# An attention and mixture-of-experts kernel on Trainium2: zeroed rows in place of fills, scatters spread over slots, later weight splits and another last stage

### What does this kernel compute?

```python
x = L0_attn_x                                   # (4, 512, 128) float32
x = x + layernorm(encoder_block(layernorm(x)))  # attention, NB_HEADS = 16
xf = layernorm(x).reshape(-1, 128)
xn = layernorm(xf) * ln_scale + ln_bias
probs = softmax(xn @ gate_w.T)                  # 8 experts
tk_probs, tk_idx = top_k(probs, 2)
tk_probs = tk_probs / (sum(tk_probs) + EPS)
w = sum(tk_probs[..., None] * onehot(tk_idx), axis=1)
out = swiglu(xf, sWg, sWu, sWd)                 # the shared expert
for e in range(8):
    out = out + w[:, e:e+1] * swiglu(xf, Wg[e], Wu[e], Wd[e])
x = x + layernorm(out)
```

### Which lines change?

- The gate logits leave the shared bank by a plain copy one slot earlier; the scale by 1/sigma, which GpSimd's power gives, is applied afterwards in SBUF. The power stands ahead of the weight split in GpSimd's order.
- GpSimd splits the weights of five experts (the shared one and 0 to 3), one in 16 slots in place of one in 8. The other four are split by ScalarE (high part) and VectorE (low part) in the steps of the shared expert.
- The two scatters of each of the pair's two tiles go to four slots (60, 65, 68, 73; nearer for the last pairs) in place of two and two at slots 60 and 62.
- All rows of xsD that a scatter may hit or a block may read are written with zeros during the attention slots, one DMA for each pair of tiles. The eight fills, whose addresses needed the final counts, are gone. A row's target is now the larger of the number stored in it and a dump row of its own block, one small VectorE operation for each block.
- The block table stands on 39 partitions in place of along one.
- The wait ahead of a block's load is on its buffer's transpose and target, with 6 buffers in place of 9. The last slots are dealt out in half steps.
- The last stage goes in five groups (4, 4, 4, 2, 2 tiles) in place of four, and ScalarE normalises in place of VectorE.

```diff
-ROUTE_AT = dict(square=45, spread=46, guard=47, root=48, logits=49, scaled=50, shifted=51, top=52, place=53, number=54,
-                chosen=55, rank=57, counted=57, picked=58, running=59, row=59, send0=60, send1=62)
-ROUTE_END = dict(square=44, spread=44, guard=44, root=45, logits=48, scaled=49, shifted=49, top=49, place=49, number=49,
-                 chosen=49, rank=50, picked=51, row=51, send0=52, send1=52)
+ROUTE_AT = dict(square=45, spread=46, guard=47, root=48, logits=49, taken=50, scaled=51, shifted=51, top=52, place=53, number=54,
+                chosen=55, rank=57, counted=57, picked=58, running=59, row=59, send0=60, send1=65, send2=68, send3=73)
+ROUTE_END = dict(square=44, spread=44, guard=44, root=45, logits=48, taken=49, scaled=49, shifted=49, top=49, place=49, number=49,
+                 chosen=49, rank=50, picked=51, row=51, send0=52, send1=52, send2=52, send3=52)
+ROUTE_LATE = dict(ROUTE_AT, send1=62, send2=64, send3=66)
 REGION = NT * P + P
 NB = 2 * NT + NE - 1
 XROWS = NE * REGION + NB * P
+EARLY = (NE, 0, 1, 2, 3)
+LATE = (4, 5, 6, 7)
+FINAL = ((0, 4), (4, 8), (8, 12), (12, 14), (14, 16))
 ROW = D + 1
 TAIL_STEPS = 12
-XG, YB = 9, 4
...
-            def raw_weights(e):
-                if e >= 2:
-                    sp.wait_ge(s_wl_done, e - 1)
-                sp.dma_start(wraw[:, e % 2], wexp[:, e]).then_inc(wraw_in[e % 2], 16)
+            def raw_weights(n):
+                if 2 <= n <= len(EARLY) + 1:
+                    sp.wait_ge(s_wl_done, n - 1)
+                if n >= len(EARLY) + 2:
+                    sp.wait_ge(s_late_lo, n - len(EARLY) - 1)
+                sp.dma_start(wraw[:, n % 2], wexp[:, (EARLY + LATE)[n]]).then_inc(wraw_in[n % 2], 16)
+
+            def zero_rows(u):
+                if u == 0:
+                    sp.wait_ge(s_blank, 1)
+                else:
+                    sp.wait_ge(s_zero_w, 16 * u)
+                rows = bass.AP(tensor=xsD.tensor, offset=xsD.offset + u * 2 * P * ROW, ap=[[2 * ROW, P], [REGION * ROW, NE], [1, 2 * ROW]])
+                sp.dma_start(rows, zero[:].rearrange("p (o x) -> p o x", o=1).to_broadcast([P, NE, 2 * ROW])).then_inc(s_zero_w, 16)
+
+            def zero_rest():
+                rows = bass.AP(tensor=xsD.tensor, offset=xsD.offset + NT * P * ROW, ap=[[ROW, P], [REGION * ROW, NE], [1, ROW]])
+                sp.wait_ge(s_zero_w, 16 * PAIRS)
+                sp.dma_start(rows, zero[:, 0:ROW].rearrange("p (o x) -> p o x", o=1).to_broadcast([P, NE, ROW])).then_inc(s_zero_w, 16)
+                rows = bass.AP(tensor=xsD.tensor, offset=xsD.offset + NE * REGION * ROW, ap=[[ROW, P], [P * ROW, NE - 1], [1, ROW]])
+                sp.wait_ge(s_zero_w, 16 * PAIRS + 16)
+                sp.dma_start(rows, zero[:, 0:ROW].rearrange("p (o x) -> p o x", o=1).to_broadcast([P, NE - 1, ROW])).then_inc(s_zero_w, 16)
 
...
-                if s == 5:
-                    sp.wait_ge(s_blank, 3)
-                    rows = xsD[NE * REGION:NE * REGION + (NE - 1) * P].rearrange("(b p) d -> p b d", p=P)
-                    sp.dma_start(rows, idle).then_inc(s_fill_w, 16)
-                if s - 4 < NX:
-                    raw_weights(s - 4)
-
+                if s % 2 == 1 and 5 <= s <= 15:
+                    raw_weights((s - 3) // 2)
+                if s % 2 == 1 and 5 <= s < 5 + 2 * PAIRS:
+                    zero_rows((s - 5) // 2)
             step(NT + 2)
 
-            sp.wait_ge(s_fill, 2)
-            for e in range(NE):
-                first = sp.value_load(fill_row[0:1, e:e + 1], min_val=0, max_val=NE * REGION - P)
-                sp.dma_start(xsD[bass.ds(first, P), :], fill[:, e]).then_inc(s_fill_w, 16)
+            zero_rows(PAIRS - 1)
+            zero_rest()
+            for n in range(7, NX):
+                raw_weights(n)
+
             sp.wait_ge(s_map_done, 2)
-            sp.wait_ge(s_fill_w, 16 * (NE + 1))
+            sp.wait_ge(s_zero_w, 16 * (PAIRS + 2))
             for n in range(6):
                 sp.wait_ge(sent[n], 32 * len(range(n, NT, 6)))
             for b in range(NB):
                 if b >= XG:
-                    sp.wait_ge(y_out[(b - XG) % YB], 16 * ((b - XG) // YB + 1))
-                first = sp.value_load(row_int[0:1, b:b + 1], min_val=0, max_val=XROWS - P)
+                    sp.wait_ge(s_xt, b - XG + 1)
+                    sp.wait_ge(s_goal, b - XG + 1)
+                first = sp.value_load(row_int[b:b + 1, 0:1], min_val=0, max_val=XROWS - P)
                 sp.dma_start(xg[:, b % XG], xsD[bass.ds(first, P), :]).then_inc(xg_in[b % XG], 16)
...
-            for g in range(NG):
+            for n, (t0, t1) in enumerate(FINAL):
                 for c in range(2):
-                    rows = accD[c * NT * P + g * 4 * P:c * NT * P + (g + 1) * 4 * P].rearrange("(t p) d -> p t d", p=P)
-                    sp.dma_start(accS[:, c, 4 * g:4 * g + 4], rows).then_inc(acc_in[g], 16)
+                    rows = accD[NB * P + c * NT * P + t0 * P:NB * P + c * NT * P + t1 * P].rearrange("(t p) d -> p t d", p=P)
...
-                e, off = divmod(k - SPLIT_SLOT, 8)
-                if off == 0 and 0 <= e < NX:
-                    po.wait_ge(wraw_in[e % 2], 16 * (e // 2 + 1))
-                    po.tensor_copy(wx[:, e, 0, :], wraw[:, e % 2]).then_inc(s_wh_done, 1)
-                if off == 5 and 0 <= e < NX:
-                    po.wait_ge(s_wh_done, e + 1)
-                    po.tensor_tensor(wx[:, e, 1, :], wraw[:, e % 2], wx[:, e, 0, :].bitcast(F32), ALU.subtract).then_inc(s_wl_done, 1)
-
-            def send_rows(u, t):
+                n, off = divmod(k - SPLIT_SLOT, 16)
+                if off == 0 and 0 <= n < len(EARLY):
+                    po.wait_ge(wraw_in[n % 2], 16 * (n // 2 + 1))
+                    po.tensor_copy(wx[:, EARLY[n], 0, :], wraw[:, n % 2]).then_inc(s_wh_done, 1)
+                if off == 9 and 0 <= n < len(EARLY):
+                    po.wait_ge(s_wh_done, n + 1)
+                    po.tensor_tensor(wx[:, EARLY[n], 1, :], wraw[:, n % 2], wx[:, EARLY[n], 0, :].bitcast(F32), ALU.subtract).then_inc(s_wl_done, 1)
+
+            def send_rows(u, t, c):
 
                 po.wait_ge(s_dest, u + 1)
                 po.wait_ge(s_xf_done, t + 1)
                 po.wait_ge(s_id_done, t + 1)
-                for c in range(2):
-                    po.indirect_dma_start(xsD, bass.IndirectOffsetOnAxis(dest[:, u, 2 * (t % 2) + c:2 * (t % 2) + c + 1], 0),
-                                          xrow[:, t % 6, c, :], None).then_inc(sent[t % 6], 16)
+                po.wait_ge(s_zero_w, 16 * u + 16)
+                po.indirect_dma_start(xsD, bass.IndirectOffsetOnAxis(dest[:, u, 2 * (t % 2) + c:2 * (t % 2) + c + 1], 0),
+                                      xrow[:, t % 6, c, :], None).then_inc(sent[t % 6], 16)
...
 
             for b in range(NB):
+                po.wait_ge(s_goal, b + 1)
                 po.wait_ge(s_y_done, NT + b + 1)
-                po.indirect_dma_start(accD, bass.IndirectOffsetOnAxis(xg_i[:, b % XG, D:D + 1], 0), yb[:, b % YB], None).then_inc(y_out[b % YB], 16)
-
...
+            def rescale(n):
+                tiles, width = slice(*FINAL[n]), FINAL[n][1] - FINAL[n][0]
+                po.wait_ge(s_fin_st, 2 * n + 2)
+                po.tensor_tensor(rs4[:, tiles], ve4[:, tiles], mhalf[:, 0:width], ALU.pow).then_inc(s_fin_pw, 1)
+                po.wait_ge(s_fin_pw, n + 1)
+                po.tensor_tensor(nb4[:, tiles], negm[:, tiles], rs4[:, tiles], ALU.mult).then_inc(s_fin_nb, 1)
...
-                u = route_at(k, "scaled")
+                u = route_at(k, "taken")
                 if u is not None:
                     two = slice(2 * u, 2 * u + 2)
-                    ve.wait_ge(s_root, u + 1)
                     ve.wait_ge(s_lg_mm, u + 1)
-                    ve.tensor_tensor(lsh[:, two], m_ps[:, 384:400].rearrange("p (t e) -> p t e", t=2), each(tb[:, two], 2, NE),
-                                     ALU.mult).then_inc(s_lg_ev, 1)
+                    ve.tensor_copy(lsh[:, two], m_ps[:, 384:400].rearrange("p (t e) -> p t e", t=2)).then_inc(s_lg_ev, 1)
                 u = route_at(k, "picked")
...
+                u = route_at(k, "scaled")
+                if u is not None:
+                    two = slice(2 * u, 2 * u + 2)
+                    ve.wait_ge(s_root, u + 1)
+                    ve.wait_ge(s_lg_ev, u + 1)
+                    chained(ve.tensor_tensor(lsh[:, two], lsh[:, two], each(tb[:, two], 2, NE), ALU.mult))
...
                 ve.wait_ge(s_tab_in, 16)
...
-                ve.wait_ge(s_blank, 3)
-                ve.tensor_scalar(fill_row[:], m_ps[:, 432:432 + NE], place_p, None, ALU.add).then_inc(s_fill, 1)
-                ve.tensor_scalar(fill[:].bitcast(I32)[:, :, D], m_ps[:, 432:432 + NE], place_p, float(2 * NT * P), ALU.add, ALU.add).then_inc(s_fill, 1)
...
+                then(ve.tensor_scalar(past[here], end[here], place_p[here], None, ALU.is_le))
...
+            def late_low(n):
+                ve.wait_ge(s_late_hi, n + 1)
```

(126 more changed lines are left out.)

61 lines of the change are left out of this document (31 added, 30 removed).

### What did one profiled run look like?

The page is one execution under the profiler, slowest core; times in us unless marked ns, Lnnn a source line. Parts: engine busy times, 40 slices in busy tenths (PEclk is TensorE's granted clock), DMA queues, the critical chain, the costliest instruction groups (busy, mean ns, idle before and its releaser), DMA issues.

```text
span 454.0 us, 8476 instructions
## 1 busy us (share of the span) xinstructions
PE 345.0 (76%) x2507; PEld 161.7 (36%) x2507; DVE 313.6 (69%) x728; ACT 238.1 (52%) x486; POOL 214.6 (47%) x339
## 2 busy tenths in 40 slices
PE   5398688998998978798799888758736999996000
PEld 2142112222332323232223333447625887785000
DVE  3779667686999879868768851344663777776593
ACT  3445256676877758647657787523213455554000
POOL 5253000033675757837835566482620555555043
PEclk9779689996999989969759996896896999999555
DMA  6889853275644525514522222100022222231611
GB/s 163 174 201 231 259 121 81 46 230 116 140 108 103 107 54 112 135 28 106 116 35 54 55 48 59 40 25 2 23 71 53 60 76 78 67 85 44 186 46 46
DMA packets 111643, 42.97 MB, mean 95 GB/s; under 512 B 81872, under 2 KB 104656, under 8 KB 111600
## 3 DMA queue, kind: packets, MB, share of 16 engines
q1 hardware_dynamic: 107792, 37.42, 35.2%
q0 software_dynamic: 2272, 4.67, 3.2%
q10 hardware_dynamic: 1536, 0.34, 0.4%
HBM read 23.97 MB, written 18.31 MB: 93 GB/s over the span
## 4 chain that ended last, share of the span: by engine, by line
PE 39%; DVE 17%; POOL 13%; issue 13%; DMA 6%; SPq 6%; ACT 4%; POOLq 0%; ACTq 0%; DVEq 0%
PE pv_ps L1434 7%; DVE nmx L860 6%; POOL xsD L590 4%; PE pair L1338 4%; PE pair L1471 4%; PE pair L1382 3%; PE pair L1492 3%; PE pair L1473 3%; PE pair L1472 3%; DVE hb L903 2%; PE m_ps L1265 2%; ACT sl L1192 2%; PE m_ps L1401 2%; SPq L416 2%; PE pair L1480 1%
## 5 line engine op out<-in xcount | busy, mean ns | idle before, releaser
L860 DVE TENSOR_REDUCE nmx<-pair 128x2 f32<-128x1024 f32 x128 | 155.1, 1217 | 44.6 <-PE pair L1338 44.4
L1182 ACT ACTIVATE arena<-pair 128x1024 f32<-128x1024 f32 x86 | 86.4, 1017 | 36.8 <-PE pair L1382 36.7
L1338 PE MATMUL pair<-stK,stQ 48*128 48x512 bf16 x256 | 54.9, 425 | 9.8 <-DMA stK<-stack 8.2
L1382 PE MATMUL pair<-stQ,stK 50*128 50x512 bf16 x256 | 54.2, 420 | 10.0 <-DVE nmx L860 8.5
L678 POOL DMA_INDIRECT accD<-yb,xg x39 | 37.3, 956 | 48.6 <-DVE yb L916 48.0
L1434 PE MATMUL pv_ps<-arena,vap 128*16 128x256 f32 x688 | 58.1, 425 | 0.0
L1182 ACT ACTIVATE E_late<-pair 128x1024 f32<-128x1024 f32 x42 | 42.3, 1016 | 17.7 <-PE pair L1382 17.5
L903 DVE TENSOR_TENSOR hb<-sl,pair 128x256 f32<-128x256 f32 x55 | 23.1, 420 | 41.1 <-ACT sl L1192 34.7
L1192 ACT ACTIVATE sl<-pair 128x256 f32<-128x256 f32 x55 | 21.1, 384 | 48.1 <-PE pair L1473 48.1
L590 POOL DMA_INDIRECT xsD<-arena,dest x32 | 32.9, 1029 | 17.5 <-DVE dest L840 10.1
L1338 PEld LDWEIGHTS pair<-stK,stQ 48*128 48x128 bf16 x256 | 12.8, 95 | 71.7 <-issue 41.3
(11 more groups left out here) (208 smaller groups left out, 659.7 us busy)
## 6 DMA issues: line engine op xcount, KB each, us to landing
arena<-biasF SPq DMA_DIRECT2D x16, 262.0 KB, 4.8
attD<-arena SPq DMA_DIRECT2D x16, 256.0 KB, 2.2
arena<-in_wexp SPq DMA_DIRECT2D x9, 384.0 KB, 4.2
stQ<-stack SPq DMA_DIRECT2D x32, 96.0 KB, 2.7
stK<-stack SPq DMA_DIRECT2D x32, 96.0 KB, 3.0
xg<-xsD SPq DMA_DIRECT2D x39, 64.5 KB, 1.8
stack<-parts SPq DMA_DIRECT2D x6, 384.0 KB, 3.4
arena<-attD SPq DMA_DIRECT2D x32, 64.0 KB, 2.4
```

The source lines that it names most:

```text
L860: ve.tensor_reduce(nmx[:, t % 2, jj, :, qt], pair[score_pair(k)][:], AX.X, ALU.max, negate=True).then_inc(s_s_max, 1)
L1182: ac.activation(E[n % 6], pair[scoreT_pair(k)][:], ACT.Exp).then_inc(s_e_done, 1)
L1338: mm = pe.matmul(bank[2 * score_pair(k) + half], columns(stQ[t % 4], half, jj, STACK)[:, P * qt:P * qt + P], columns(stK[t % 4], half, jj, ...
L1382: mm = pe.matmul(bank[2 * scoreT_pair(k) + half], columns(stK[t % 4], half, jj, KROWS)[:, P * kt:P * kt + P], columns(stQ[t % 4], half, jj ...
```

### What were the times without the change?

| | before |
|---|---|
| median of 3 runs | 451.26 us (451.04 to 453.73) |
| the profiled execution | 455.86 us, span 454.0 us |
| PE busy | 345.0 us (76%) |
| DVE busy | 313.6 us (69%) |
| ACT busy | 238.1 us (52%) |
| POOL busy | 214.6 us (47%) |
| DMA | 42.97 MB, mean 95 GB/s |

### What was expected?

Four stretches were each given their own limit: GpSimd's order and VectorE's near floor in the slots, TensorE in the blocks. From 451.3 us, less 8, 1, 7 and 4, came 431.3, so 431 us, range 419 to 443.

### What happened to the run time?

| | before | after |
|---|---|---|
| median of 4 runs each | 452.5 us (451.04 to 454.07) | 427.86 us (424.63 to 435.65) |
| the profiled execution | 455.86 us, span 454.0 us | 427.47 us, span 425.7 us |
| PE, DVE, ACT, POOL busy | 345.0, 313.6, 238.1, 214.6 us | 329.7, 313.4, 246.3, 207.1 us |
| DMA moved | 42.97 MB | 51.44 MB |

The account below looks back on a forecast made before the run.

Parts of the forecast that it names:

- The slots: Attention slots: spreading scatters, moving four of nine splits and freeing the logits' bank were to return 8 us.
- VectorE as a near floor: Attention slots: VectorE, busy 36.1 of 40 us where they run best, was held to be near its floor.
- The zero writes: Slower case, 0.03: writes delay each second tile over 3 us, eight times; 39 blocks stretch 0.2 us each; near 456 us.
- The shared expert's steps: Shared expert's steps: four splits move to ScalarE and VectorE, which have room; with finer dealing of slots, about 1 us saved.
- The gap before the first block: Between last rank and first block: without fills, the first load should land near 337 us, saving 7 us.
- The blocks: The blocks, bound by TensorE, were to keep their pace; the extra VectorE operation fits in its idle time.
- The last stage: From 424 us: normalising moves to ScalarE, three ahead of the last statistics; shorter last group about 1 us; 4 us together.

### Why was the prediction right in its sum and wrong in its terms?

The forecast was 431 us with a range of 419 to 443; 427.9 us was measured. The sum was near by luck: none of its terms was, and they missed to both sides. The main cause of the gain: in the kernel before, VectorE multiplied the gate logits out of a bank that TensorE needed next, and waited for a power on GpSimd that stood behind a train of four row scatters (about 1 us each) and a 1.8 us weight split. Three times between 120 and 250 us TensorE stood still for 2.3 to 2.4 us, and its clock was then near half for about 3, 10 and 17 us. With the three parts that break this train put back together, and all else left changed, the kernel took 445.6 us (0.985 of the time before) in place of 427.9 (0.943), and the last slot's maxima started at 263.3 us in place of 247.6 (263.7 before the change).

- **The slots, forecast at 8 us, gave 16.1 us.** This is the step that failed. The mechanism was half right: GpSimd's order stood on the chain, with scatters at 7.3% and splits at 2.3% of it. But nothing in the rows gives the 8 us, and the clock of 0.77 between 200 and 240 us was only named beside them, without a price. It was a result of the waits. With all three parts put back and the 2.4 us waits filled with eight products that nobody reads, the clock stayed at 1.00 from 144 to 240 us, and the three tiles with the long wait took 15.4 us each in place of 20.6, 18.8 and 18.4, against 12.7 us for a tile without it. The waits themselves thus cost 8.1 us and the half clock behind them 11.7 us. That is more than the 16.1 us, as the changed kernel's own tiles take 13.2 us and not 12.7; what those 0.5 us are was not isolated. The trace of before showed it: from 192 to 200 and from 224 to 232 us the clock was 0.50, just behind a stretch in which TensorE was busy only 5.8 and 5.1 of 8 us. At 0.50 score products of 0.40 us took 0.61. The two levels are 2.4 and 1.2 GHz. The Trainium skill, page "TensorE: Matmul & The Clock Gate", section "Part 1: The HAM clock gate (the "warmup" mystery)", says of the lower level that "the default state is throttled, and activity releases the throttle". The traces agree in the direction: the clock fell at the waits, rose again under work, and held where the wait was filled. They also show how slow the release can be: behind the third wait TensorE worked without a pause from 224 to 238 us at 0.50.
- **The gain could not be split over the parts.** Put back alone, scatters, logits and splits moved the last maxima by -2.0, +2.6 and +0.2 us; in pairs by +2.3, +4.5 and +0.4; all three by +15.7. With scatters and logits back but no split in front of the power, TensorE's longest wait for the logits was 0.7 us and the clock held at 1.00 until 208 us. Only the whole train made three waits of 2.4 us for the bank. With scatters and splits back and the bank free, TensorE still had one wait of 2.33 us, for the maxima, and the clock fell behind it. These are single executions, so differences of a few us are not to be read as the worth of a part.
- **VectorE as a near floor held.** It is busy 36.5, 36.7 and 35.9 us of each 40 us from 120 to 240 us now, in place of 36.1, 31.0 and 31.5. That the slots have little more to give in this way is argued from these shares and was not tried.
- **The zero writes were seen as the risk, and no net cost shows in the slots.** The kernel moved 8.5 MB more, and the store of the numerators behind the zeros in the queue took 6.3 to 6.6 us to land in place of 2.2, and stood on the chain each second tile. But VectorE waited for the numerators only 2.7 us in all between 100 and 260 us (1.3 us before), and the kernel with the three parts put back, which writes the same zeros, had its last maxima 0.4 us before those of the kernel without them and the same 12.7 us for a tile without a long wait. (The 456 us given for this case do not follow from its own terms: 431.3 with eight times 3 us and 39 times 0.2 us is 463.)
- **The shared expert's steps, forecast at 1 us, gave 6.7 us**, from the last maxima to the last row numbers (64.1 to 57.4 us). Room on ScalarE and VectorE for the moved splits was taken for no cost. In three of the four pairs of kernels that differ only in the splits this stretch was 4 to 6 us shorter with the splits back on GpSimd (52.1 against 57.4 us, 59.8 against 63.7, 57.7 against 64.0); in the fourth it was 56.1 against 55.4. With the splits alone put back the kernel took 422.7 us (ratio to before 0.934, interval 0.925 to 0.943, against 0.943, 0.936 to 0.950): the move looks like a loss, though the intervals overlap. The spread scatters work the other way: with them alone put back the stretch was 6.3 us longer and the kernel took 433.7 us (0.960, 0.949 to 0.970). With all three parts put back it was 57.7 us, about as in the changed kernel, so the 6.7 us come almost whole from something else in the change. The finer dealing of the slots is the likely cause; it was not tried alone. This stretch also moves by itself: the filled kernel, which differs only in the slots, had 61.5 us where the same kernel unfilled had 57.7.
- **The gap before the first block, forecast at 7 us, gave 4.4 us.** The fills left the path as forecast, but the last scatters took their place: four at 1.27 us apart, 2.28 us to land, and a load of 3.23 us, where 1.78 us had been read from before.
- **The blocks, forecast to keep their pace, took 1.2 us more**, with 39 added operations of 0.15 us on VectorE. These are not the cause: the two kernels with all three parts back make them too and took 73.8 and 73.7 us, as before the change. What takes the 1.2 us was not isolated.
- **The last stage, forecast at 4 us, gave 2.9 us.** It was said that three groups' normalising stood ahead of the last statistics; the rows had two, of 1.0 us. From the first sum to the power behind the last statistics the gain is 1.2 us (19.1 to 17.9 us), less than the two normalisings took, and behind it 1.7 us. Two groups of two tiles in place of one of four are the likely reason; they were not tried alone.

In numbers: the slots and the shared expert's steps gave 13.8 us more than their terms (8.1 and 5.7), the gap, the blocks and the last stage 4.9 us less (2.6, 1.2 and 1.1), and 0.6 us was lost ahead of the last stage: 20 + 13.8 - 4.9 - 0.6 is 28.3 us, the difference of the spans.

### What carries over to other kernels?

Where an engine off the critical path has a fixed order, look for the instruction in it that frees a bank for TensorE, and add up all that stands in front of it. Here 4 us of scatters, 1.8 us of split and the bank cost the slots at most 4.5 us in every smaller combination and 15.7 us together, so an undo of one part at a time would have called each one worthless there. Take data out of a shared bank by a copy that waits for nothing else, and scale it afterwards. And price a wait of TensorE from the stretch behind it too: here a wait of 2.4 us made its tile 2.7 us longer at a clock of 1.00, and 4.0 to 7.9 us longer where the clock fell behind it.

### What did the runs show of the hardware?

Waits of TensorE of 2.3 to 2.4 us, in slots in which it was otherwise busy about 7 of 8 us, were followed each time by a granted clock of 0.50: three times in the kernel before, for about 3, 10 and 17 us. Waits of up to 0.7 us for the same bank left it at 1.00 until 208 us. The length of one wait does not decide it alone: a wait of 0.93 us for the maxima was followed by about 7 us near 0.50 in the kernel with the logits back, and one of 0.74 us by about 3 us in the changed kernel.

Eight 128x128 float32 products whose result nobody reads, 2.05 us, in the place of the wait kept the clock at 1.00 and took the three tiles from 57.8 us together to 46.1. The whole kernel went from a ratio of 0.985 (0.976 to 0.994) to 0.970 (0.961 to 0.979).

VectorE's operation on x_s, the 128x128 float32 rows of a tile, took 1.90 us each of the three times that GpSimd's 1.8 us subtraction started 0.05 us before it, and 0.33 us in the tiles between. It did so in all three kernels that have the long wait.
